# Row maxima of an attention kernel turned through DRAM, and V of two units projected together

### What does this kernel compute?

```python
q = (lat @ Wq) * 64 ** -0.5; k = kv_input @ Wk; v = kv_input @ Wv   # kv_input: context, then latents
sim = einsum('bhqd,bhfd->bhqf', q, k)
sim = sim - max(sim, axis=-1)                  # one maximum per query and head
alphas = softmax(sim); out = einsum('bhqf,bhfd->bhqd', alphas, v)
x = x + out.reshape(b, 512, 1024) @ Wo
x = x + moe_ffn(layernorm(x))
```

### Which lines change?

From unit 1 on, VectorE joins the maxima into a dense tile `nmr`, a DMA stores it to a DRAM row in runs of 16 bytes, and two DMAs load the row of each head into QR. So that a partition's four values are neighbours in the row, the maxima of partition p are now those of tokens 4p to 4p+3. The transposes and ScalarE's copy remain for unit 0 only. V of units 0 and 1 is projected in plain float32 ahead of the loop; for later units the V weights of two units are loaded together, split into high and low parts (ScalarE, GpSimd), and projected in three F32R passes of 256 columns per key tile, three of the six tiles in each unit. ScalarE's two loops are unrolled.

```diff
+        def store_rows(u):
+            sp.wait_ge(joined, u + 1)
+            sp.dma_start(row_max[u].rearrange("h (p t) -> p h t", t=QT), nmr[:, :, :].bitcast(F32)).then_inc(rows_stored, 16)
+        def load_rows(u):
+            sp.wait_ge(st_done, u * STU)
+            sp.wait_ge(rows_stored, 16 * u)
+            for h in range(2):
+                sp.dma_start(QR[DH * h:DH * h + 1, :].bitcast(F32), row_max[u, h:h + 1, :]).then_inc(rows_in, 16)
...
+        def values_low(i):
+            pool.wait_ge(wv_high, i)
+            nc.gpsimd.tensor_tensor(wv_lo[:, :, :], wvg[:, :, :], wv_hi[:, :, :].bitcast(F32), ALU.subtract)\
+                .then_inc(wv_low, 1)
...
+        def v_part(u):
+            g, t0 = value_part(u)
+            act.wait_ge(v_done, u + 2)
+            nc.scalar.activation(V[g % 2][:, :, t0:t0 + VT, :].rearrange("p a k n -> p k a n"),
+                                 psS[1][:, 0:KT * P].rearrange("p (k a n) -> p k a n", k=VT, a=2), ACT.Copy).then_inc(v_out, 1)
...
-            nc.vector.tensor_tensor(nmw[:, :, :, 0], nm2[:, :, 0, :], nm2[:, :, 1, :], ALU.min).then_inc(joined, 1)
+            nc.vector.tensor_tensor(nmr[:, :, :].rearrange("p h t -> p t h"), nm2[:, :, 0, :], nm2[:, :, 1, :], ALU.min)\
+                .then_inc(joined, 1)
...
+        def project_v_part(u):
+            g, t0 = value_part(u)
+            b = g // (GROUPS_V // B)
+            pe.wait_ge(wv_low, g)
+            for t in range(VT):
+                at = KEY_AT[t0 + t]
+                dst = psS[1][:, 2 * P * t:2 * P * t + 2 * P]
+                hi, lo = [w[:, :, :].rearrange("p a n -> p (a n)") for w in (wv_hi, wv_lo)]
+                nc.tensor.matmul(dst, kv_hi[:, b, at:at + P], hi, start=True, stop=False)
+                nc.tensor.matmul(dst, kv_hi[:, b, at:at + P], lo, start=False, stop=False)
+                last = nc.tensor.matmul(dst, kv_lo[:, b, at:at + P], hi, start=False, stop=True)
+            last.then_inc(v_done, 1)
...
+            tokens = slice(P * t, P * t + P) if u == 0 else slice(t, S, QT)
             for h in range(2):
                 r = slice(DH * h, DH * h + DH)
-                last = nc.tensor.matmul(psX[n % 2][:, 512 * h:512 * h + HALF], QH[par][r, P * t:P * t + P],
+                last = nc.tensor.matmul(psX[n % 2][:, 512 * h:512 * h + HALF], QH[par][r, tokens],
...
+                if n == 0 and j == len(parts) - 1:
+                    if u == 0:
+                        pe.wait_ge(rows_out, 1)
+                    else:
+                        pe.wait_ge(rows_in, 32 * u)
...
-            project_v(u, vb)
+            project_v_part(u)
...
-            max_rows(u)
+            pe.wait_ge(max_done, u * 2 * QT + 2 * QT)
...
-        project_v(0, 0)
+        project_v(0, range(KT))
...
-        next_max(0, 0, range(4, 2 * QT))
+        next_max(0, 0, (4, 5))
+        project_v(1, range(VT))
+        next_max(0, 0, (6,))
+        project_v(1, range(VT, KT))
+        next_max(0, 0, (7,))
```

More of the change, by code:

```diff
@@ L43 @@
 LAST_SUMS = 4
+GROUPS_V = UNITS // 2
+VT = KT // 2
 COMB_AT = 10
@@ L77, in build @@
     wv = sb("wv", [P, P])
+    wvg = sb("wvg", [P, 2, P])
+    wv_hi = sb("wv_hi", [P, 2, P], F32R)
+    wv_lo = sb("wv_lo", [P, 2, P], F32R)
     wq_hi = sb("wq_hi", [P, 2, P], F32R)
@@ L88, in build @@
     KR = sb("KR", [P, P], F32R)
-    V = [sb(f"V{u}", [P, KT, P]) for u in range(2)]
+    V = [sb(f"V{g}", [P, 2, KT, P]) for g in range(2)]
     nm2 = sb("nm2", [P, QT, 2, 2])
     nmw = sb("nmw", [P, QT, 2, DH])
+    nmr = sb("nmr", [P, 2, QT], F32R)
     PR = [sb(f"PR{u}", [P, KT, 2, S]) for u in range(2)]
@@ L128, in build @@
     cb = [PR[b][:, :, :, :].rearrange("p k h s -> p (k h) s") for b in range(B)]
+    row_max = nc.dram_tensor("row_max", [UNITS, 2, S], F32, kind="Internal").ap()
     comb_rows = nc.dram_tensor("comb_rows", [B, E_N, S], F32, kind="Internal").ap()
@@ L148, in build @@
     bias_ready, con_normed = sem("bias_ready"), sem("con_normed")
+    ld_vg, wv_high, wv_low = (sem(n) for n in ("ld_vg", "wv_high", "wv_low"))
     kv_high, kv_low, wq_high, wq_low = (sem(n) for n in ("kv_high", "kv_low", "wq_high", "wq_low"))
@@ L166, in build @@
     stored = sem("stored")
+    rows_stored, rows_in = sem("rows_stored"), sem("rows_in")
     def turn_bank(b):
@@ L195, in h_tile, with value_part @@
         return h_kept[CHUNKS[g][1]] if kept(g) else hT[g % 3][:, :]
+    def value_part(u):
+        return ((u + 1) // 2, 0) if u % 2 else (u // 2, VT)
     def den_bank(u):
@@ L260, in load_v, with load_vg @@
             sp.dma_start(wv[:, :], wqkv[u % PAIRS][:, 2, :]).then_inc(ld_v, 16)
+        def load_vg(i):
+            if i > 1:
+                sp.wait_ge(wv_low, i - 1)
+            a = 2 * i % PAIRS
+            sp.dma_start(wvg[:, :, :], wqkv[a:a + 2, :, 2, :].rearrange("a p n -> p a n")).then_inc(ld_vg, 16)
+        def store_rows(u):
[6 more added lines that the diff above has]
+                sp.dma_start(QR[DH * h:DH * h + 1, :].bitcast(F32), row_max[u, h:h + 1, :]).then_inc(rows_in, 16)
         def load_wo(u):
@@ L267, in _ @@
         load_qk(1)
+        load_vg(1)
         for u in range(UNITS):
@@ L270, in _ @@
                 load_qk(u + 2)
-            if u + 1 < UNITS:
-                load_v(u + 1)
+            if u == 0:
+                load_v(1)
+            if u % 2 == 0 and u // 2 + 2 < GROUPS_V:
+                load_vg(u // 2 + 2)
+            if u >= 1:
+                store_rows(u)
             if u >= 2:
                 load_wo(u - 1)
+            if u >= 1:
+                load_rows(u)
         load_wo(UNITS - 1)
@@ L365, in _ @@
         latents_normed(1)
-        sums(0, 0)
+        weights_low(2)
+        values_low(1)
+        sums(0, 0, split=False)
         expert_weights_low(0, w1s)
@@ L371, in _ @@
         with pool.Fori(1, PAIRS - 1) as i:
-            sums(2 * i, 0)
+            weights_low(2 * i + 2)
+            values_low(i + 1)
+            sums(2 * i, 0, split=False)
             sums(2 * i + 1, 1)
@@ L408, in k_high, with v_copy, values_high @@
             nc.scalar.activation(KH[nb][:, :].rearrange("p (a n) -> p a n", a=2), key_halves, ACT.Copy).then_inc(k_hi, 1)
-        def v_copy(u, par):
+        def v_copy(u):
             act.wait_ge(v_done, u + 1)
-            nc.scalar.activation(V[par][:, :, :].rearrange("p k n -> p (k n)"), psS[1][:, 0:KT * P], ACT.Copy).then_inc(v_out, 1)
+            nc.scalar.activation(V[0][:, u, :, :].rearrange("p k n -> p (k n)"), psS[1][:, 0:KT * P], ACT.Copy).then_inc(v_out, 1)
+        def v_part(u):
[3 more added lines that the diff above has]
+                                 psS[1][:, 0:KT * P].rearrange("p (k a n) -> p k a n", k=VT, a=2), ACT.Copy).then_inc(v_out, 1)
+        def values_high(i):
+            act.wait_ge(ld_vg, 16 * i)
+            nc.scalar.activation(wv_hi[:, :, :], wvg[:, :, :], ACT.Copy).then_inc(wv_high, 1)
         def exp_tile(u, par, b, n):
@@ L429, in unit @@
             k_high(u + 1, other)
-            v_copy(u, par)
+            if u == 0:
+                v_copy(0)
+                v_copy(1)
+            else:
+                v_part(u)
             q_high(u + 1, other)
-            rows(u)
+            if u == 0:
+                rows(0)
             if split:
                 weights_high(u + 2)
+            if u % 2 == 0 and u // 2 + 1 < GROUPS_V:
+                values_high(u // 2 + 1)
             for n in range(KT):
@@ L486, in _ @@
         inputs_high(1)
-        with act.Fori(1, PAIRS // 2) as i:
+        for i in range(1, PAIRS // 2):
             unit(2 * i, 0, 0)
             unit(2 * i + 1, 1, 0)
-        with act.Fori(PAIRS // 2, PAIRS - 1) as i:
+        for i in range(PAIRS // 2, PAIRS - 1):
             unit(2 * i, 0, 1)
@@ L493, in _ @@
         unit(UNITS - 2, 0, 1, split=False)
-        v_copy(UNITS - 1, 1)
-        rows(UNITS - 1)
         token_deviations(0)
@@ L654, in join @@
             dve.wait_ge(max_done, (u + 1) * 2 * QT)
-            if not isinstance(u, int) or u > 0:
-                dve.wait_ge(mrow_done, u)
-            nc.vector.tensor_tensor(nmw[:, :, :, 0], nm2[:, :, 0, :], nm2[:, :, 1, :], ALU.min).then_inc(joined, 1)
+            if isinstance(u, int) and u == 0:
+                nc.vector.tensor_tensor(nmw[:, :, :, 0], nm2[:, :, 0, :], nm2[:, :, 1, :], ALU.min).then_inc(joined, 1)
+                return
+            if not isinstance(u, int) or u > 1:
+                dve.wait_ge(rows_stored, (u - 1) * 16)
+            nc.vector.tensor_tensor(nmr[:, :, :].rearrange("p h t -> p t h"), nm2[:, :, 0, :], nm2[:, :, 1, :], ALU.min)\
+                .then_inc(joined, 1)
         def add_out(u, b):
@@ L941, in project_q, with project_v @@
             parts_product(left[0], 0, kv_hi[:, b, lat_cols], kv_lo[:, b, lat_cols]).then_inc(q_done, 1)
[L943 to L946, removed]
+        def project_v(u, tiles):
+            if tiles[0] == 0:
+                pe.wait_ge(ld_v, 16 * (u + 1))
+                if u == 1:
```

(20 more changed lines are left out.)

### Where does the old version spend its time?

How to read it: one execution, slowest core, us unless ns; L and a number is a source line. 1 busy time by engine, 2 the same in 40 slices (tenths; PEclk the granted TensorE clock), 3 DMA queues, 4 the chain that set the end, 5 groups by cost and what they waited for, 6 DMA issues and landing times.

```text
span 366.9 us, 5777 instructions
## 1 busy us (share of the span) xinstructions
PE 354.9 (97%) x2123; PEld 213.1 (58%) x2123; DVE 256.3 (70%) x440; ACT 177.4 (48%) x224; POOL 214.0 (58%) x126
## 2 busy tenths in 40 slices
PE   8779999999999999999999999999999999999996
PEld 3347474747474747474747474747474646366562
DVE  5897884948494949494949494949494966388674
ACT  2258482727272727272828272728281666238230
POOL 3356979876666767676767575858584841500000
PEclk9999999999999999999999999999999999999999
DMA  6600000000101010100000000010000000330062
GB/s 173 198 21 16 7 16 14 18 29 2 29 2 29 2 29 2 29 2 29 2 29 2 29 3 29 2 29 2 14 5 11 7 2 7 126 109 0 5 205 82
DMA packets 13696, 12.32 MB, mean 34 GB/s; under 512 B 2260, under 2 KB 10952, under 8 KB 13672
## 3 DMA queue, kind: packets, MB, share of 16 engines
q1 hardware_dynamic: 13384, 11.92, 10.8%
q10 hardware_dynamic: 288, 0.07, 0.1%
HBM read 11.39 MB, written 0.59 MB: 33 GB/s over the span
## 4 chain that ended last, share of the span: by engine, by line
PE 84%; DVE 6%; ACT 3%; DMA 2%; SPq 2%; issue 1%; POOL 1%; DVEq 0%
PE psS L979 24%; PE psX L989 22%; PE psX L953 7%; PE psS L946 5%; PE psX L999 4%; PE psX L1018 4%; PE psS L923 2%; ACT PR L419 2%; SPq L282 2%; PE psS L928 2%; PE psX L967 2%; DVE nm L649 2%; PE psS L989 1%; PE psX L910 1%; PE psS L929 1%; PE psS L930 1%
## 5 line engine op out<-in xcount | busy, mean ns | idle before, releaser
L353 POOL TENSOR_TENSOR SUM<-SUM,PR 128x1024 f32<-128x1024 f32 x62 | 147.2, 2374 | 5.8
L649 DVE TENSOR_REDUCE nm<-psX 128x2 f32<-128x672 f32 x128 | 104.5, 852 | 14.1 <-PE psX L953 13.0
L419 ACT ACTIVATE PR<-psS 128x1024 f32<-128x1024 f32 x64 | 64.0, 1026 | 102.5 <-PE psS L979 102.4
L348 POOL TENSOR_TENSOR SUM<-PR 128x1024 f32<-128x1024 f32 x16 | 38.4, 2397 | 82.0 <-ACT PR L419 69.8
L989 PE MATMUL psX<-PR,V 128*64 128x512 f32 x360 | 83.2, 596 | 0.0
L629 DVE STREAM_TRANSPOSE dturn<-psX 128x512 f32<-128x512 f32 x15 | 10.7, 717 | 63.3 <-PE psX L999 63.3
L989 PEld LDWEIGHTS psX<-PR,V 128*64 128x64 f32 x360 | 24.6, 137 | 45.2 <-issue 45.2
L953 PE MATMUL psX<-KH,QH 64*128 64x336 f32 x256 | 41.1, 354 | 3.1 <-DVE nm L649 1.7
L979 PE MATMUL psS<-QH,KH 64*128 64x512 f32 x192 | 40.0, 413 | 0.9 <-ACT PR L419 0.2
L953 PEld LDWEIGHTS psX<-KH,QH 64*128 64x128 f32 x256 | 23.9, 184 | 27.4 <-issue 13.0
L979 PE MATMUL psS<-QH,KL 64*128 64x512 f32 x192 | 38.0, 390 | 0.0
(11 more groups left out here) (185 smaller groups left out, 491.6 us busy)
## 6 DMA issues: line engine op xcount, KB each, us to landing
PR<-comb_rows SPq DMA_DIRECT2D x32, 128.0 KB, 3.0
wqk<-in_wqkv SPq DMA_DIRECT2D x16, 128.0 KB, 2.1
wv<-in_wqkv SPq DMA_DIRECT2D x16, 64.0 KB, 1.8
wop<-in_wo SPq DMA_DIRECT2D x16, 64.0 KB, 1.7
w1s<-in_w SPq DMA_DIRECT2D x1, 544.0 KB, 5.1
w3s<-in_w SPq DMA_DIRECT2D x1, 544.0 KB, 6.8
x_tok<-in_xt SPq DMA_DIRECT2D x2, 256.0 KB, 3.5
acc<-in_xT SPq DMA_DIRECT2D x1, 512.0 KB, 7.3
```

Of the source, the lines that this page charges most:

```text
L348: nc.gpsimd.tensor_tensor(s[:, :, :], pr[:, 0], pr[:, 1], ALU.add).then_inc(sum_step if tiles > 2 else sum_done, 1)
L353: nc.gpsimd.tensor_tensor(s[:, :, :], s[:, :, :], pr[:, t], ALU.add)\
L419: nc.scalar.activation(PR[par][:, n, :, :].rearrange("p h s -> p (h s)"), psS[n % 2][:, :], ACT.Exp, scale=SCALE, **bias)\
L649: nc.vector.tensor_reduce(nm2[:, n // 2, n % 2, :], psX[n % 2][:, :].rearrange("p (h n) -> p h n", h=2)[:, :, 0:HALF], AX.X, ALU.max, nega ...
```

### What were the times without the change?

| | |
|---|---|
| median of 3 runs | 368.74 us (368.72 to 369.98) |
| the profiled execution's own time | 368.73 us |
| its span in the trace | 366.9 us |
| TensorE busy | 354.9 us (97%) |
| DVE, ACT, POOL busy | 256.3, 177.4, 214.0 us |
| one middle unit, 198.64 to 216.84 us | 18.20 us |
| of it K and V projections, 198.64 to 200.91 | 2.27 us |
| Q and output projection, 200.91 to 202.57 | 1.66 us |
| turning products, 202.57 to 203.10 | 0.53 us |
| values of the first five tiles, 203.10 to 207.44 | 4.34 us |
| denominators and last values, 207.44 to 209.26 | 1.82 us |
| score tiles and next maxima, 209.26 to 216.84 | 7.58 us |

### What was expected?

TensorE, at 97% share, was taken to bound the kernel. A gain of 6 to 6.5 us, less up to 1 us in the prologue and possibly some tenths in unit 2, netted about 5.5 us: 363.0 us, range 357.5 to 370.0.

### Did it help?

The edit cost 7.0% of the run time.

The changed kernel takes 395.32 us (median of 4 runs, 391.81 to 397.15) against 368.73 us before: a ratio of 1.070, with a 95% interval of 1.062 to 1.078. The profiled execution took 391.81 us; its span is 390.0 us, where it was 366.9 us.

A forecast was written before the change was run, and what follows sets the result against it.

The forecast's parts named there:

- the new path through DRAM: Middle unit: join ends 201.82, two transfers of 3.3 us end near 208.5, need comes near 209.4, so it hides.
- The gain of TensorE: Each middle unit: turning products removed, about 0.53 us, and V projected faster; together about 0.7 us gained.
- V projected in faster passes: Each middle unit: nine passes of 256 columns take 1.05 to 1.2 us, replacing about 1.25 us.
- The net gain under the limit of GpSimd's sums: Denominators need POOL sums that do not move: 0.55 us kept in eleven or twelve units, 6 to 6.5 us.
- the way to the other side: Maxima's every-fourth-token operand load doubles unhidden: 1.5 us a unit, 0.8 net, near 381 us; slower by over 0.5%: 0.22.
- The prologue gave back: Prologue: V of unit 1 waits for a ScalarE copy ahead of the last maxima, losing up to 1 us.

### Why was the prediction wrong?

363.0 us was forecast, in a range of 357.5 to 370.0, and 395.32 us was measured.

- **The main cause, which the forecast lacked: the order of SyncE's queue.** In the five units 2, 4, 6, 8 and 10 the store of the row of maxima stood behind the load of the next V weights, and that load waits until GpSimd has split the weights before, which it does only after the sums of the unit before. The store went out 6.7 us after the maxima were joined, in unit 2 10.9 us. TensorE waited 19.25 us for the row in the five units, and the units 2 to 13 lost some 6 us more after the waits, at a lower granted clock. With the weight load alone moved behind the row's load, the kernel took 366.47 us, 28.9 us less; with the load left in its place and a second buffer in place of the wait, it took 367.52 us. So it was the wait ahead of the store, and not the way through DRAM.
- **The step that failed.** The forecast let the new path through DRAM hide: it added two transfers of 3.3 us to the end of the join, at 201.82 us in a middle unit, which gave 208.5 against a need at 209.4. The two transfers were priced high enough. With the weight load moved, the store took 1.6 to 3.4 us to land and no unit waited for the row; where TensorE did wait for it, the row was used 1.7 to 2.5 us after its load was issued. What was wrong is the start. The sum took the store to be issued when its data are ready, but SyncE issued it only after the weight load ahead of it, and the forecast did not go through what stands there, although the diff shows both the place and the wait. The Trainium skill, "DMA: Bandwidth & Descriptors", section "Anatomy of one DMA — SWDGE (gpsimd) path", states, in an account of DMAs issued by GpSimd, that any semaphore wait happens on the issuing sequencer before dispatch. The timeline of SyncE's queue agrees: in unit 10 the store was issued 0.45 us after the weight load that had held it.
- **The gain of TensorE was right.** 0.7 us a unit were forecast from the turning products taken out and V projected in faster passes. The stretch from the key projection to the denominators fell from 8.80 to 8.09 us, also in the units that waited for the row. V took 1.06 us to the next projection's start in unit 10, within the 1.05 to 1.2 us forecast for it.
- **The net gain under the limit of GpSimd's sums was nearly right in size.** The denominators need these sums, so only 0.55 us a unit were forecast for eleven or twelve units, 6 to 6.5 us. With the late weight load and the maxima read at neighbouring tokens as well, the twelve units 2 to 13 took 211.12 us in place of 218.37 us: 7.25 us, 0.60 us each. In a unit of that kernel the sums ended at 220.65 us and the weight load of the denominators started at 220.71 us. With the late weight load alone, the read at every fourth token left 4.08 us of the gain, 0.34 us each.
- **The price of reading every fourth token was named as the way to the other side, and then left out of the sum.** That rival took the load as doubled and not hidden, 1.5 us a unit. One load grew from 184 to about 306 ns, and most of it hid: 0.27 us showed in the stretch behind the denominators, 9.74 against 9.47 us. The kernel's time fell by 4.5 us when this read was undone too; 3.2 us of that lie in the units 2 to 13, and 0.9 us lie in unit 1 and belong to the chance told in the last point. The Trainium skill, "SBUF — State Buffer", in the table "Specifications (TRN2)", gives lines of 16 bytes and says that full bandwidth needs at least two hits per line. Every fourth float32 lies in a line of its own, and the trace agrees in direction, with 306 against 184 ns.
- **The prologue gave back 1.7 us, not up to 1 us, and unit 1 lost 0.9 us that the forecast did not have.** In the prologue V of unit 1 waited 1.10 us for ScalarE's copy, as forecast, and held up the last two maxima; with the maxima read at neighbouring tokens the prologue gave back 1.2 us. Unit 1 took 18.94 us in place of 18.03 us. In it a multiplication of the context by its mask on VectorE took 2.50 us, beside one of GpSimd's additions, and TensorE waited 0.87 us for the work behind it. It took 0.32 us before, and also in the kernel with the maxima read at neighbouring tokens; there TensorE did not wait for it, and unit 1 took 17.97 us.

Without the wait ahead of the store the change is worth 2.2 us (368.71 to 366.47 us). With the read at every fourth token undone as well it was 6.8 us (361.94 us), in a kernel whose row of maxima then stands in another order of tokens than its queries; that is no repair as it stands, and the 0.9 us of unit 1 is in it by chance.

### What carries over to other kernels?

Do not start a new transfer in your sum when its data are ready, but when all that stands before it in its engine's queue has been issued; here that was 6.7 us later. Go through that queue one unit at a time and write beside each entry what it waits for and when that comes. A load that refills a single buffer waits for that buffer's last reader; put it behind the transfers that the critical engine needs, or give it a second buffer. When data are laid out anew to please a transfer, look at who else must now read in the new order, and price that read.

### What did the runs show of the hardware?

- A weight load of 64 partitions by 128 float32 columns took 184 ns from neighbouring columns and about 306 ns from every fourth one. Most of the difference hid: with the stride undone the busy time of these loads fell by 13.6 us (37.5 to 23.9 us), and the kernel's time by 4.5 us, of which 3.2 us in the twelve units 2 to 13.
- After its wait of 7.15 us in unit 2 TensorE ran at a lower clock. The busy times of the stretch behind that wait, in the kernel after (PE, PEld, DVE, ACT, POOL, then the granted clock):

```profile
74.01:78.14 4.13, 4.13 (x22) 3.34 (x22) 0.86 (x1) 2.05 (x2) 0.48 (x1) 0.53 0.10 31
```

  The granted clock was 0.53, near the lower of its two levels, 1.2 of 2.4 GHz; it was 0.80 over the wait itself, and in the 11 us before the wait, and again from 78.14 us on, it was 1.00, the higher. After the wait of 3.39 us in unit 10 the products first ran on at 0.93 for 1.6 us, then at 0.51 from 235.16 to 238.40 us, with TensorE busy throughout, and then at 1.00. After the shortest wait, 2.65 us, the clock stayed at 1.00. So four of the five waits cost more than their length: in all the units lost 25.25 us for 19.25 us of waiting. The changed kernel's times spread from 391.81 to 397.15 us, and its mean clock from 0.978 down to 0.953, the slowest run having the lowest clock; with the weight load moved, and so without the waits, they stayed between 366.32 and 366.50 us.
- On VectorE the join of eight values per partition took 0.17 us in unit 0 of the kernel before, where no sum was under way on GpSimd, and 1.71 us as the median of that kernel; in the kernel after the median was 1.53 us, so the output's new layout did not remove this. In a middle unit of before it ended at 201.82 us, when two of four additions on GpSimd that ran from 196.94 to 206.68 us were through (201.81 us by equal shares). The multiplication by the mask in unit 1 shows the same: started at 42.53 us, 0.02 us after an addition of GpSimd began, it took 2.50 us; started 0.06 us before one, it took 0.32 us.
